# Reordered FFN pieces in the steps, and the last two tiles of a fused attention and FFN layer in parts

### What does this kernel compute?

```python
q, k, v = x @ Wq + bq, x @ Wk + bk, x @ Wv + bv
logits = einsum('bik,bjk->bij', q, k); logits = where(causal, -inf, logits)
probs = softmax(logits, axis=1) / sqrt(1024)
x = layernorm(x + x + einsum('bij,bjv->biv', probs, v))
s = x @ Win + bin_                       # 1024 -> 64
h = relu(s[..., None] * W1 + b1)         # 64 x 16
g = einsum('btmh,mh->btm', h, W2) + b2   # 64
x = layernorm(x + g @ Wout + bout)       # 64 -> 1024
```

### Which lines change?

In the steps from 12 on, `ffn_o(s-2)` at the end of a step becomes `ffn_o(s-3)` behind the first two read matmuls of the next step (`ffn_o(9)` of step 11 moves likewise), and `ffn_t` goes behind 0 to 2 matmuls of the second read half. VectorE does the residual before the relus in the early steps and `norm2` earlier in the late ones. Tiles 14 and 15 take their first norm by `bn_stats` in parts; the read of tile 15 is done in 512, 384 and 128 columns, with the FFN pieces of tiles 13 and 14 between them; of tile 15's relus ScalarE does four instead of five. `norm2` of tiles 12 and 13 goes from VectorE to ScalarE. Of tile 15's last normalization the second half goes to Pool, and its store to ScalarE's queue. At the start the last activation chunk is copied in two halves, and the first weight product begins with its left half for two chunks.

```diff
+TQ = {12: 0, 13: 1, 14: 2, 15: 2}
@@ value pass, first weight product
+                        if kc == 7 and b == 0 and vt == 0 and i == 2:
+                            t.wait_ge(vX0, 9)
-            for kc in range(6):
+            for kc in range(2):
                 t.wait_ge(sWk[kc], 16)
                 t.wait_ge(sWq[kc], 16)
                 for dc in range(4):
                     if kc == 0:
+                        t.wait_ge(vV, 25 + dc)
+                    bmm(dc, 0, kc)
+            for kc in range(2):
+                for dc in range(4):
+                    if kc == 0:
                         t.wait_ge(vV, 29 + dc)
+                    bmm(dc, 1, kc)
+            for kc in range(2, 6):
...
@@ Pool
+            g.wait_ge(vBn, 7)
+            g.wait_ge(vMv, 3)
+            g.wait_ge(aRt, 3)
+            g.tensor_scalar(xsl(15)[:, 512:1024], xsl(15)[:, 512:1024], mv[:, 2, 0:1],
+                            rstd[:, 31:32], ALU.subtract, ALU.mult).then_inc(gZ, 1)
@@ TensorE
+            def read_c(it, c, w, lo, hi):
+                b = at(it, c)
+                for jc in range(lo, hi):
+                    o = COFF[jc] + (it - jc) * 128
+                    ins = t.matmul(ps[:, b:b + w], P[:, o:o + 128],
+                                   V[:, jc * VS + c:jc * VS + c + w],
+                                   start=(jc == 0), stop=(jc == it))
+                if hi == it + 1:
+                    ins.then_inc(pRh if c + w < D else pR, 1)
...
-                if s == LATE - 1:
-                    ffn_o(s - 2)
-                else:
+                if s < LATE - 1:
                     if s >= 3:
                         ffn_o(s - 3)
                     if s >= 2:
                         ffn_t(s - 2)
-            for s in range(LATE, NT + 1):
-                read_v(s - 1, 0, 0, s)
-                if s < NT:
-                    score(s, 0)
+            for s in range(LATE, NT):
+                read_v(s - 1, 0, 0, 2)
+                ffn_o(s - 3)
+                read_v(s - 1, 0, 2, s)
+                score(s, 0)
+                tq = TQ[s]
+                read_v(s - 1, 1, 0, tq)
                 ffn_t(s - 2)
-                read_v(s - 1, 1, 0, s)
+                read_v(s - 1, 1, tq, s)
                 ffn_g(s - 2)
                 read_s(s - 1)
-                ffn_o(s - 2)
+            read_v(15, 0, 0, 7)
+            ffn_o(13)
+            read_v(15, 0, 7, 12)
+            ffn_t(14)
+            read_v(15, 0, 12, 16)
+            read_c(15, 512, 384, 0, 9)
+            ffn_g(14)
+            read_c(15, 512, 384, 9, 16)
+            ffn_o(14)
+            read_c(15, 896, 128, 0, 16)
+            read_s(15)
             ffn_t(15)
             ffn_g_last(15)
             ffn_o(15)
@@ VectorE
             for s in range(LATE):
+                if s >= 2:
+                    resid(s - 2)
                 if s >= 3:
                     vrelu(s - 3)
-                if s >= 2:
-                    resid(s - 2)
...
-            resid_half(15, 0)
-            resid_half(15, 1)
-            moments(0)
+            resid_part(14, 0, 0, 512)
+            resid_part(14, 1, 512, 512)
+            moments(0, 2, 2)
+            gev(13)
+            scale(15)
+            sev(14)
+            zpre(13)
+            vrelu(14)
+            resid_part(15, 0, 0, 512)
             gev(14)
+            resid_part(15, 1, 512, 384)
+            resid_part(15, 2, 896, 128)
+            moments(1, 3, 5)
+            zsum_half(14, 0)
             sev(15)
+            zsum_half(14, 1)
             vrelu(15)
-            zsum(14)
+            zmean_halves(14)
             gev(15)
-            zmean(14)
-            norm2(13)
             zpre_half(15, 0)
             zpre_half(15, 1)
-            moments(1)
+            moments(2, 2, 7)
             norm2_half(15, 0)
-            norm2_half(15, 1)
@@ ScalarE
-            stat1(14)
+            root(0, 14)
+            norm2(12)
             relu(14)
             stat2(13)
-            root(15, 0, aLn, aRs)
+            norm2(13)
+            root(1, 15)
             relu(15)
             stat2(14)
...
+            norm2(14)
+            root(2, 31)
+            a.wait_ge(gZ, 1)
+            a.dma_start(out=z_h[15 * 128:16 * 128, 512:1024],
+                        in_=xsl(15)[:, 512:1024]).then_inc(sZst, 16)
```

More of the change, by code:

```diff
@@ L115, in build_nc @@
     b2c = sbl("b2c", [M, 1], F32)
-    b2x = sbl("b2x", [M, 1], F32)
+    b2x = sbl("b2x", [M, 2], F32)
     nb1 = sbl("nb1", [128, 8], F32)
@@ L186, in build_nc @@
     pRh, pOh, vBn, vMv = sem("pRh"), sem("pOh"), sem("vBn"), sem("vMv")
-    vRh, vZh, aNb, aZ = sem("vRh"), sem("vZh"), sem("aNb"), sem("aZ")
+    vRh, vZh, aRl, aRt, aNb, aZ, gZ = (
+        sem("vRh"), sem("vZh"), sem("aRl"), sem("aRt"), sem("aNb"), sem("aZ"), sem("gZ"))
     vBr, pBv, aBv = sem("vBr"), sem("pBv"), sem("aBv")
@@ L286, in _ @@
                     if kc == 0:
-                        t.wait_ge(vV, 29 + dc)
+                        t.wait_ge(vV, 25 + dc)
[3 more added lines that the diff above has]
+                    if kc == 0:
+                        t.wait_ge(vV, 29 + dc)
+                    bmm(dc, 1, kc)
+            for kc in range(2, 6):
+                t.wait_ge(sWk[kc], 16)
+                t.wait_ge(sWq[kc], 16)
+                for dc in range(4):
                     for h in range(2):
@@ L378, in _ @@
                 v.wait_ge(sX0[kc], 16)
-                v.tensor_copy(xT3[:, kc, 0:512], x0f[:, kc * 512:(kc + 1) * 512]).then_inc(vX0, 1)
+                for c in range(0, 512, 256 if kc == 7 else 512):
+                    w = 256 if kc == 7 else 512
+                    v.tensor_copy(xT3[:, kc, c:c + w],
+                                  x0f[:, kc * 512 + c:kc * 512 + c + w]).then_inc(vX0, 1)
             v.wait_ge(aBv, 1)
@@ L474, in _ @@
                             in_=xt_h[1, kc, :, :]).then_inc(sX1[kc], 16)
-            s.wait_ge(vX0, 8)
+            s.wait_ge(vX0, 9)
             s.dma_start(out=winf, in_=win_h).then_inc(sWin, 16)
@@ L490, in build_nc, with at @@
         w2d = sbr("w2d", [128, 8 * 128], BF16)
-        bst = sbr("bst", [128, 2, 12], F32)
-        mv = sbr("mv", [128, 2, 2], F32)
-        nb2 = sbr("nb2", [128, 1], F32)
+        bst = sbr("bst", [128, 3, 18], F32)
+        mv = sbr("mv", [128, 3, 2], F32)
+        nb2 = sbr("nb2", [128, 3], F32)
+        def at(it, c):
+            return BASE[SLOT["o", 15]] if c == 896 else BASE[SLOT["r", it]] + c
         def xsl(it):
@@ L568, in read_v @@
                 if vt == 0 and lo == 0:
-                    into(k, (vY, it + 1))
+                    into(k, (vY, it + 1) if it < 14 else (vRh, 2))
                 for jc in range(lo, hi):
@@ L579, in read_v @@
                     ins.then_inc(pR, 1)
-                if it == 15 and vt == 0:
+                if it >= 14 and vt == 0 and hi == it + 1:
                     ins.then_inc(pRh, 1)
+            def read_c(it, c, w, lo, hi):
[7 more added lines that the diff above has]
+                    ins.then_inc(pRh if c + w < D else pR, 1)
             def ffn_t(it):
@@ L611, in ffn_g_last @@
             def ffn_g_last(it):
-                for n, k in enumerate((0, 5, 1, 6, 2, 7, 3, 4)):
-                    if k < NRA:
+                for n, k in enumerate((0, 4, 1, 5, 2, 6, 3, 7)):
+                    if k < NRA - 1:
                         t.wait_ge(aH, NRA * it + k + 1)
                     else:
-                        t.wait_ge(vH, (8 - NRA) * it + k - NRA + 1)
+                        t.wait_ge(vH, (8 - NRA) * it + k - NRA + 2)
                     ins = t.matmul(g15_ps, w2d[:, k * 128:(k + 1) * 128],
@@ L627, in _ @@
                                start=(k == NRA), stop=(k == 7))
+            for k in range(NRA - 1, 8):
+                ins = t.matmul(ps[:, BANK7 + 1:BANK7 + 2], w2d[:, k * 128:(k + 1) * 128],
+                               b1h[:, k:k + 1], start=(k == NRA - 1), stop=(k == 7))
             ins.then_inc(pB2, 1)
@@ L730, in sev @@
             def sev(it):
-                v.wait_ge(aRs, it + 1)
+                if it < 14:
+                    v.wait_ge(aRs, it + 1)
+                else:
+                    v.wait_ge(aRt, it - 13)
                 v.wait_ge(pSp, it + 1)
@@ L744, in gev @@
                                 (g15_ps if it == 15 else g_ps)[0:M, :],
-                                b2x[:, 0:1], None, ALU.add).then_inc(vG, 1)
+                                b2x[:, it // 15:it // 15 + 1], None, ALU.add).then_inc(vG, 1)
             def vrelu(it):
@@ L750, in vrelu @@
                     v.wait_ge(pG, it - 1)
-                for k in range(NRA, 8):
+                for k in range(NRA - it // 15, 8):
                     v.tensor_scalar(HT[:, (it % 2) * D + k * 128:(it % 2) * D + (k + 1) * 128],
@@ L769, in zmean, with zsum_half, zmean_halves, resid_part @@
                                 None, ALU.mult).then_inc(vNm2, 1)
+            def zsum_half(it, h):
+                v.wait_ge(pO, it + 1)
```

(82 more changed lines are left out.)

### What did one profiled run look like?

The page is one execution under the profiler, slowest core; times in us unless marked ns, Lnnn a source line. Parts: engine busy times, 40 slices in busy tenths (PEclk is TensorE's granted clock), DMA queues, the critical chain, the costliest instruction groups (busy, mean ns, idle before and its releaser), DMA issues.

```text
span 322.5 us, 5887 instructions; the slowest of 8 cores (320.5 to 322.5 us)
## 1 busy us (share of the span) xinstructions
PE 300.9 (93%) x2053; PEld 150.4 (47%) x2053; DVE 155.9 (48%) x372; ACT 152.4 (47%) x329; POOL 18.7 (6%) x35
## 2 busy tenths in 40 slices
PE   3879999999999999999999999999999999999860
PEld 0234444434457465445554455455455455555430
DVE  1243334441010003454756866774663687666775
ACT  3357000000422331545758677765755776676544
POOL 0004970000000000000000000000000000000000
PEclk9999999999999999999999999999999999999985
DMA  6999999999600891000000331231231131110015
GB/s 146 323 338 275 159 155 176 153 155 174 95 2 2 177 304 76 0 0 3 0 2 20 111 127 58 81 130 66 69 133 65 67 130 66 68 64 39 31 67 195
DMA packets 16254, 34.67 MB, mean 108 GB/s; under 512 B 2465, under 2 KB 4513, under 8 KB 16226
## 3 DMA queue, kind: packets, MB, share of 16 engines
q1 hardware_dynamic: 10016, 25.44, 24.0%
q0 software_dynamic: 6208, 8.86, 18.7%
q10 hardware_dynamic: 2, 0.00, 0.0%
HBM read 34.76 MB, written 8.39 MB: 134 GB/s over the span
## 4 chain that ended last, share of the span: by engine, by line
PE 87%; DVE 3%; DMA 3%; SPq 3%; issue 2%; ACT 1%; DVEq 0%; ACTq 0%
PE ps L530 18%; PE ps L574 17%; PE ps L234 15%; PE ps L546 13%; PE ps L277 9%; PE ps L347 4%; DMA P_sb<-xt 3%; PE ps L604 2%; PE ps L594 2%; SPq L465 1%; PE ps L360 1%; SPq L467 1%; PE ps L558 1%; PE ps L562 1%; DVE xs_sb L723 1%
## 5 line engine op out<-in xcount | busy, mean ns | idle before, releaser
L234 PE MATMUL ps<-wv_sb,xT_sb 128*128 128x512 bf16 x256 | 60.8, 400 | 4.5 <-DVE xT_sb L379 3.7
L574 PE MATMUL ps<-V_sb,P_sb 128*128 128x512 bf16 x272 | 63.6, 379 | 0.0
L530 PE MATMUL ps<-xT_sb,Kp_sb 128*128 128x512 bf16 (+3 forms) x320 | 62.1, 347 | 0.0
L234 PEld LDWEIGHTS ps<-wv_sb,xT_sb 128*128 128x128 bf16 x256 | 25.3, 101 | 40.4 <-issue 15.6
L546 PE MATMUL ps<-xT_sb,B_sb 128*128 128x512 bf16 x192 | 43.4, 379 | 0.4 <-DVE xs_sb L723 0.3
L530 PEld LDWEIGHTS ps<-xT_sb,Kp_sb 128*128 128x128 bf16 x320 | 29.3, 98 | 27.1
L919 ACT ACTIVATE HT_sb<-ps,b1x_sb,w1c_sb 128x128 bf16<-128x128 f32 x80 | 29.7, 460 | 23.1 <-PE ps L588 23.1
L574 PEld LDWEIGHTS ps<-V_sb,P_sb 128*128 128x128 bf16 x272 | 25.9, 98 | 28.6
L456 ACT ACTIVATE B_sb<-ps 128x1024 bf16<-128x1024 f32 x8 | 7.9, 1026 | 61.8 <-PE ps L277 61.8
L385 DVE TENSOR_TENSOR V_sb<-ps,bvb_sb 128x512 bf16<-128x512 f32 x32 | 19.9, 684 | 32.5 <-PE ps L234 32.5
L872 ACT ACTIVATE P_sb<-ps,eb_sb 128x1024 bf16<-128x1024 f32 (+7 forms) x24 | 20.7, 863 | 19.2 <-DVE eb_sb L689 19.1
(11 more groups left out here) (110 smaller groups left out, 244.5 us busy)
## 6 DMA issues: line engine op xcount, KB each, us to landing
xs_sb<-x SPq DMA_DIRECT2D x16, 512.0 KB, 4.3
z<-xs_sb SPq DMA_DIRECT2D x15, 512.0 KB, 2.6
Kp_sb<-wv SPq DMA_DIRECT2D x16, 256.0 KB, 9.3
P_sb<-xt SPq DMA_DIRECT2D x16, 256.0 KB, 9.9
xT_sb<-xt POOLq DMA_DIRECT2D x8, 256.0 KB, 10.3
wkT_sb<-wkT POOLq DMA_DIRECT2D x8, 256.0 KB, 22.4
wqT_sb<-wqT POOLq DMA_DIRECT2D x8, 256.0 KB, 23.4
P_sb<-wvT POOLq DMA_DIRECT2D x1, 2048.0 KB, 43.9
```

What stands on the lines that cost most here:

```text
L234: return t.matmul(ps[:, k * 1024 + vt * 512:k * 1024 + vt * 512 + 512], xT[:, kc * T + tt * 128:kc * T + tt * 128 + 128], wv[:, kc * D + v ...
L530: ins = t.matmul(ps[:, BASE[k] + s0:BASE[k] + s0 + sw], Kp[:, kc * T + jc * 128:kc * T + jc * 128 + 128], xT[:, kc * T + i0 + s0:kc * T + ...
L574: ins = t.matmul(ps[:, k * 1024 + vt * 512:k * 1024 + vt * 512 + 512], P[:, o:o + 128], V[:, jc * VS + vt * 512:jc * VS + vt * 512 + 512], ...
```

### How fast was the old version?

| | |
|---|---|
| time, median of 3 | 323.23 us |
| time of the profiled execution | 324.02 us |
| its span, slowest core | 322.5 us (others 320.5 to 321.9) |
| granted TensorE clock, mean by core | 0.979 to 0.985 of full speed |
| TensorE busy | 300.9 us (93%) |
| VectorE, ScalarE busy | 155.9 us (48%), 152.4 us (47%) |
| Pool busy | 18.7 us (6%) |
| TensorE's part of the chain that ended last | 87% |

### What was expected?

TensorE, busy 93% of the span, was taken to bound the kernel almost to the end. About 1.0 us up to its last read and 1.4 us in the tail made 2.4: 323.2 to 320.8, shaded to 320.6 us, range 319.0 to 322.6.

### What happened to the run time?

Change in run time: -0.58%.

The changed kernel takes 321.6 us (median of 7 runs, 321.42 to 322.81), against 324.13 us for the kernel before (median of 7 runs). The ratio leaves out one slow execution among these seven, at 368.96 us: it is 0.9942, with a 95% interval of 0.992 to 0.9964, that is 0.6% or 1.9 us faster (means of 323.73 and 321.85 us). In the profiled executions the slowest core's span fell from 322.5 to 319.9 us, at the same granted clock (0.979 to 0.985 and 0.979 to 0.984 by core).

The account below looks back on a forecast made before the run.

Parts of the forecast that it names:

- The forecast's terms for the tail: Behind the last read: 0.9 us from the shorter last piece, 0.3 from relus, 0.3 from the split normalization; written sum 1.4.
- TensorE's last read ends 1.0 us earlier: Up to the last read matmul: removed waits and a halved activation copy, less FFN work moved ahead, give about 1.0 us.
- about 1.7 us go: TensorE's listed waits at output projection, transposition, first weight product and key projection: matmuls put in front remove about 1.7 us.
- the 0.2 us allowed on top for smaller gaps: Late steps: smaller issue gaps go too, so the forecast was shaded from 320.8 to 320.6 us.
- 0.9 us back: Tile 14's FFN matmuls, two pieces at 0.43 us net each, now run before the last read and cost 0.9 us.
- Tail: 0.9 us for the shorter last piece, 0.3 us for the relus: Behind the last read: residual and statistics at 0.25 us each for 0.69 save 0.9 us; ScalarE's four relus save 0.3.
- The last normalization: 0.3 us if Pool is not much slower: Kernel's end: splitting the two halves over VectorE and Pool, with two store queues, saves 0.3 us.
- The strongest way to the other side: Late steps and kernel's end: late residual sums in four steps plus a slower Pool half would give about 325 us.
- The score waiting for the projection's residual sum in the shared PSUM slot: Late steps: score follows the projection's residual sum in one PSUM slot; VectorE might be 1 us late in four steps.
- Pool's half being 1 us longer: Last normalization: the feared case that Pool's half takes 1 us longer.

### Why was the prediction right or wrong?

The main cause of the measured 1.9 us: most waits of TensorE ahead of the last read are gone, which shortened the way from the first weight product to the last read by 2.4 us. Behind it the way to the last normalization became 1.0 us shorter, but the last normalization itself, half of it on Pool, gave 1.5 us back. In the two traces the last read matmul ends 3.1 us earlier (306.06 to 302.99 us, medians of the eight cores); 0.7 us of this lies ahead of the first weight product and did not recur as a whole in the other runs with the same start. With TensorE's order of the late steps put back alone the kernel took 323.44 us: its ratio to the kernel before rose from 0.9942 to 0.9983, with intervals that overlap (up to 0.9964, from 0.9954), and in the trace the way from the first score to the last read became 1.3 us longer. With the half put back on VectorE alone the kernel took 320.65 us, ratio 0.9886 (0.9862 to 0.991).

**Direction, range and size.** 320.6 us was forecast, 2.6 us less than before, in a range of 319.0 to 322.6 us; 321.6 us was measured, a gain of 1.9 us. That the forecast held was in part luck: two misses of opposite sign nearly cancelled, 1.4 us more than forecast on TensorE and 1.8 us less at the last normalization. (The forecast's terms for the tail, 0.9, 0.3 and 0.3 us, sum to 1.5 and not to the 1.4 us written.)

**"TensorE's last read ends 1.0 us earlier": mis-sized, it was 2.4 us from the first weight product on (3.1 us in the two traces).** The mechanism was right, since putting the order back brought the waits back. The step that failed is the term "about 1.7 us go", taken from the waits that the view lists; the 0.2 us allowed on top for smaller gaps was the right idea and far too little. The list understates. At the first weight product it shows 0.3 us, and a run with the old start (the last activations copied in one piece, both halves of the product from the beginning) measured 0.49 us more within the product and 0.6 us ahead of it (0.14 us of that is the halved copy: on core 0 the next matmul came 0.57 instead of 0.71 us behind the copy's start). In the product before, each of the next three output slices began 0.17 us late, too short to be listed. The timelines of the first 5 us of the product show it, first before, then after:

```profile
70.68 5.62 PE L277 MATMUL ps<-wqT_sb,wkT_sb 128*128 128x512 bf16 x23 [0.30 <-DVE V_sb L385]
```

```profile
69.48 5.78 PE L281 MATMUL ps<-wqT_sb,wkT_sb 128*128 128x512 bf16 x26
```

23 matmuls in 5.62 us against 26 in 5.78 us: three matmuls more in 0.16 us more, and one takes 0.216 us when they follow each other (eight of 512 columns of a score begin 1.73 us ahead of the next matmul). So 0.49 us of waiting lay in a row that calls itself busy. The reason can be read there: the matmul rows last 379 ns each, while matmuls start 216 ns apart, so a wait counts as idle only where it exceeds the 0.16 us of modelled overlap. The same holds in steps 12 to 15: 0.37, 0.18, 0.39 and 0.44 us were gained, where the view listed 0.2 us at a time or nothing. By their starts the projections at the ends of steps 11 to 14 came 0.39, 0.36, 0.33 and 0.30 us late in the kernel before; the 0.18 us is so small because a new wait of 0.18 us came in there (see the last paragraph of this section).

**"0.9 us back" for the FFN of tile 14 ahead of the last read: right.** From the 64-wide projection of tile 14 to the last read's end it took 9.43 us before and 9.52 us after, so this work used up the 0.7 us wait of the transposition and the smaller waits there, and 0.1 us more; the forecast's terms gave 0.2 us more.

**"Tail: 0.9 us for the shorter last piece, 0.3 us for the relus": right within 0.2 us.** 1.03 us was measured; with the piece put back to 512 columns 0.81 us of it went. The residual and the statistics of 128 columns took 0.29 us each, where 0.25 us was estimated. The relus were not put back by themselves.

**"The last normalization: 0.3 us if Pool is not much slower": wrong, it cost 1.5 us.** This is the step with the wrong sign. The price of Pool's operation was not in the trace of before, and the prediction put in the case that was hoped for. Pool takes 2.32 us for the half that VectorE does in 0.55 us. Splitting it could only gain if Pool needed less than the 1.00 us in which VectorE does both halves. Done on VectorE alone, the end came 1.2 us sooner behind the normalization's start, and the kernel took 320.65 us instead of 321.6 us; the other 0.3 us are within the spread of the cores. The second store queue brought nothing (0.9893 with it, 0.9886 without).

**The strongest way to the other side** had two parts. The score waiting for the projection's residual sum in the shared PSUM slot, feared at 1 us in each of four steps, came to 0.18 us in one: the score of step 13, on all eight cores. The changed kernel's waits view, empty between 120 and 303 us, does not list it, but the starts on core 4 show it. The 11 read matmuls ahead of the score should hold it up until 270.92 us, VectorE's residual sum ends at 270.94 us, and the score begins at 271.09 us; with the old order of the projections no late score begins late:

```profile
268.54 2.54 PE L599 MATMUL ps<-V_sb,P_sb 128*128 128x512 bf16 x11
270.86 0.08 DVE L814 DVE_READ_ACCUMULATOR xs_sb<-xs_sb,rstd_sb,ps 128x1 f32 x1
271.09 1.14 PE L555 MATMUL ps<-xT_sb,Kp_sb 128*128 128x384 bf16 x6
```

Pool's half being 1 us longer did occur, and was larger.

### What carries over to other kernels?

A list of waits is a lower bound on an engine with pipelined work: compare the start-to-start distance of equal instructions with their undisturbed distance, and the difference is the waiting that can be won by putting independent work in front. Before a piece of the last chain is split over a second engine, that engine must be faster than the time in which the first does both parts, and its price has to be measured; a free engine is not a fast one. A change of many parts should be taken apart by stage, since a gain of more than 3 us can hide a loss of 1.5 us that a few lines undo; and a stage's gain counts only if it recurs in other runs that keep that stage.

### What did the runs show of the hardware?

- Pool takes 2.06 us for a subtract and multiply of 128 x 512 float32 values by per-partition scalars, 3.7 times VectorE's 0.55 us. Spans on Pool are rough in the profile, but without Pool's half the end came 1.2 us sooner. The Trainium skill's page "GPSIMD Engine Reference" (section "Engine selection") calls elementwise operations with one input roughly line-rate on this engine; the measurement differs, and decides.
- With VectorE's normalization beside it for 0.55 us, Pool took 2.32 us, 0.26 us more; VectorE lost nothing. The same page (section "Key points") says that the two share their SBUF interfaces and contend when VectorE runs in a two-port mode or reads two inputs from SBUF; the 0.26 us agrees, but no row shows which mode ran.
- A copy cut in two halves takes 0.49 us against 0.43 us for the whole, and still lets the consumer of the first half begin 0.14 us earlier.
